# Router products taken from centred tokens, eight router digits beside the strips, 64-row patch transposes, and one state update and one rotation per slot

## What was changed

- The router product is taken from the centred tokens (before the division by the root) into `base` rather than `yraw`, and its sums are multiplied by the roots afterwards, in one link of the router's chain. The products of the first two quarters move into retention; the last pair's products, sums and roots come in another order, and `base` is written after the router's keys.
- Eight digits, not five, are asked beside the strips (`FIRST_ASKING`, `NEARLY`); the first layer norm of the next pair moves behind the remaining digits in the FFN.
- A patch transpose of 128 rows becomes two of 64 rows into two PSUM banks; the patch banks are no longer double-buffered.
- The state is updated once for each slot of 256 tokens (decay per 256, other mask and tables), with one wider product of keys and values.
- The rotation is one DVE instruction over a joined table, not three. The sums of the second layer norm in retention are taken by halves of a quarter.
- In the last pair, the first fills of the FFN move into the end of retention; `LATE_FILLS` shift.

```diff
             def router_product(j, q):
-                pool.wait_ge(s_norm, at(j, NORMS, LQ + q + 1))
-                pool.wait_ge(s_ss, at(j, NORMS, LQ + q + 1))
-                nc.gpsimd.tensor_tensor(quarter(yraw, q), quarter(xn, q),
+                pool.wait_ge(s_cent, at(j, NORMS, LQ + q + 1))
+                pool.wait_ge(s_fin, at(j, LR, 0))
+                nc.gpsimd.tensor_tensor(quarter(base, q), quarter(xn, q),
...
             def base_quarter(j, q):
                 pool.wait_ge(s_norm, at(j, NORMS, LQ + q + 1))
-                pool.wait_ge(s_fin, at(j, LR, 0))
+                pool.wait_ge(s_w, at(j, LQ, q + 1))
...
+            def keys_made(j):
+                pool.wait_ge(s_chain, at(j, NCHAIN, NKEYS))
...
             def retention(j):                               # POOL
...
+                    if t == 8 or t == 13:
+                        router_product(j, t // 5 - 1)
...
                 normalise(j, 1, 1)
+                router_product(j, 2)
                 if is_last(j):
                     root(j, 1, 2)
-                    normalise(j, 1, 2)
+                    router_product(j, 3)
                     root(j, 1, 3)
-                    for q in range(LQ):
-                        router_product(j, q)
+                    keys_made(j)
                     for q in range(LQ):
                         base_quarter(j, q)

             def involution(j):                              # POOL
-                router_product(jn, 0)
-                router_product(jn, 1)
                 root(jn, 1, 2)
+                router_product(jn, 3)
+                root(jn, 1, 3)
                 normalise(jn, 1, 2)
...
                 normalise(jn, 1, 3)
-                router_product(jn, 3)
-                base_quarter(jn, 2)
-                base_quarter(jn, 3)
+                keys_made(jn)
+                for q in range(LQ):
+                    base_quarter(jn, q)

-        SUM_STRIPS = (1, 2, 4, 7)
-        FIRST_ASKING = NG - 5
+        SUM_STRIPS = {1: (0,), 3: (1, 2), 4: (3,)}
+        FIRST_ASKING = NG - 8
-        LATE_FILLS = {1: 4, 2: 5, 5: 6, 6: 7}
-        NEARLY = 5
+        LATE_FILLS = {3: 4, 4: 5, 6: 6, 7: 7}
+        NEARLY = NG - FIRST_ASKING

                         act.wait_ge(s_out, at(j, NSTORED, 0))
-                        act.wait_ge(s_w, at(j, LQ, LQ))
+                        act.wait_ge(s_ss, at(j, NORMS, NORMS))
                         nc.scalar.activation(yraw[:, :, 2 * q:2 * q + 2, :],

             def retention(j):                               # DVE
-                    if k >= 6 and k % 4 == 2 and (k < NSLOT or is_last(j)):
-                        ln_sum(j, 1, k // 4 - 1)
+                    if k >= 4 and k % 2 == 0 and (k < NSLOT or is_last(j)):
+                        ln_half_sum(j, (k - 4) // 4, (k - 4) // 2 % 2)
...
+                    if is_last(j) and k > NSLOT:
+                        router_sum(j, k - NSLOT - 1)
...
                 if is_last(j):
                     centre(j, 1, 3)
                     ln_var(j, 1, 3)
-                    normalise(j, 1, 3)
-                    for q in range(LQ):
-                        router_sum(j, q)
+                    router_sum(j, 2)
+                    normalise(j, 1, 2)
+                    router_sum(j, 3)

             def router_keys(j):
                 dve.wait_ge(s_w, at(j, LQ, LQ))
+                dve.wait_ge(s_rstd, at(j, NORMS, NORMS))
+                roots = st[:, :, 4, :].rearrange("p q (u c) -> p u q c", u=2)
+                link(j, nc.vector.tensor_tensor(wt[:, :, 1:COLS].rearrange("p u (q c) -> p u q c", q=LQ),
+                                                wraw[:, :, :].rearrange("p u (q c) -> p u q c", q=LQ), roots, ALU.mult))

             def ffn(j, more):                               # DVE
                 for n in range(NEARLY + 1 if more else 0, NREQ):
                     router_step(j, n)
-                    if more and n in sums:
-                        ln_sum(nx, 0, sums[n])
-                    if more and sums.get(n) == 3:
-                        centre(nx, 0, 3)
-                    if more and n in variances:
-                        ln_var(nx, 0, variances[n])
+                    if not more and n == 0:
+                        normalise(j, 1, 3)
+                if more:
+                    ln_sum(nx, 0, 0)
+                    ln_sum(nx, 0, 1)
                 router_select(j)
                 if more:
                     first_state(nx)
+                    ln_sum(nx, 0, 2)
+                    ln_var(nx, 0, 0)
+                    ln_sum(nx, 0, 3)
+                    centre(nx, 0, 3)
                 for r in range(AHEAD if more else LR):
                     result(j, r)
+                    if more and r + 1 < LQ:
+                        ln_var(nx, 0, r + 1)

             def involution(j):                              # PE
-                        pe.wait_ge(s_patch, at(j, NG, g - 1))
+                        pe.wait_ge(s_patch, at(j, NG, g))
                         for b in range(WB):
-                            last = nc.tensor.transpose(p_patch[g % 2][0:K, 128 * b:128 * b + 128],
-                                                       xblk[:, b, HS * g:HS * g + nh + 2, :].rearrange("p r s -> p (r s)"),
-                                                       const("ident"))
+                            for u in range(2):
+                                us = slice(64 * u, 64 * u + 64)
+                                last = nc.tensor.transpose(p_patch[0:K, b, u, :],
+                                                           xblk[us, b, HS * g:HS * g + nh + 2, :].rearrange("p r s -> p (r s)"),
+                                                           const("ident")[us, us])

             def keys_values(j, t):                          # PE
-                for c in range(2):
-                    for u in range(2):
-                        last = mm(ps[64 * u:64 * u + 64, 3, 64 * c:64 * c + 64],
-                                  src[:, 1, c, 64 * u:64 * u + 64],
-                                  V[:, t % VRING, c, 64 * u:64 * u + 64], start=True, stop=True)
+                for u in range(2):
+                    us = slice(64 * u, 64 * u + 64)
+                    mm(ps[us, 3, 0:128].rearrange("p (c d) -> p c d", c=2), src[:, 1, 0, us],
+                       V[:, t % VRING, 0:1, us].broadcast_to([128, 2, D]), start=True, stop=False)
+                for u in range(2):
+                    us = slice(64 * u, 64 * u + 64)
+                    last = mm(ps[us, 3, 64:128], src[:, 1, 1, us], V[:, t % VRING, 1, us], start=False, stop=True)

             def rotate(j, t):                               # DVE
-                nc.vector.tensor_tensor(to1, src, table(cos_t, 4), ALU.mult)
-                nc.vector.tensor_tensor(halves(to2, 0), halves(src, 1), table(sin_t, 2), ALU.mult)
-                nc.vector.tensor_tensor(halves(to2, 1), halves(src, 0), table(sin_t, 2), ALU.mult).then_inc(s_rot, 1)
+                nc.vector.tensor_tensor(terms[:, 2 * ring:2 * ring + 2, :].rearrange("p t (g n) -> p t g n", g=4),
+                                        src.unsqueeze(1).broadcast_to(shape),
+                                        trig[:, :, 2 * t:2 * t + 2, :].rearrange("p t c n -> p t (c n)")
+                                        .unsqueeze(2).broadcast_to(shape), ALU.mult).then_inc(s_rot, 1)

             def states(j, t):                               # DVE
-                for c in range(2):
-                    ch = 2 * t + c
-                    dve.wait_ge(s_state, at(j, CH + 1, ch + 1))
-                    nc.vector.scalar_tensor_tensor(P[:, ch % PRING, :], P[:, (ch - 1) % PRING, :], GAMMA ** 128.0,
-                                                   ps[:, 3, 64 * c:64 * c + 64], ALU.mult, ALU.add).then_inc(s_state, 1)
+                dve.wait_ge(s_state, at(j, NSLOT + 1, t + 1))
+                now = 2 * t % PRING
+                nc.vector.scalar_tensor_tensor(P[:, now:now + 2, :],
+                                               P[:, (2 * t - 1) % PRING:(2 * t - 1) % PRING + 1, :].broadcast_to([128, 2, D]),
+                                               GAMMA ** 256.0, ps[:, 3, 0:128].rearrange("p (c d) -> p c d", c=2),
+                                               ALU.mult, ALU.add).then_inc(s_state, 1)

             def retention(j):                               # PE
+                    if k > NSLOT and is_last(j):
+                        for n in (2 * (k - NSLOT) - 2, 2 * (k - NSLOT) - 1):
+                            fill(j, 1, n, pa[:, n % 2, :], ahead=1)
```

More of the change, by code:

```diff
@@ L43, in _layout @@
     at = 0
-    for name, n in (("ident", 128), ("cmask", 128), ("tri", 128), ("ones", 128), ("ymask", 64),
+    for name, n in (("ident", 128), ("cmask", 256), ("tri", 128), ("ones", 128), ("ymask", 64),
                     ("tmask", HS * WS), ("sel", 3 * PR * PC), ("blocks", 128),
@@ L65, in small_constants @@
     put("ident", 128, np.eye(128))
```

(103 more changed lines are left out.)

## The program it belongs to

```python
def tower(x, cls_tok):
    h = concat([cls_tok, involution(x)])          # (8, 4097, 64)
    n = layernorm(h)
    Q, K, V = rotate(n @ W_Q), rotate(n @ W_K), n @ W_V
    h = h + ((Q @ K.T) * decay) @ V               # decay[n, m] = 0.96875 ** (n - m), n >= m
    n = layernorm(h)                              # (h - mean) / sqrt(var + eps)
    weights = n @ wr + br                         # one number for each token
    sel = top_k(weights, 2048)[:2047]
    y = (gelu(n[sel] @ w1 + b1) @ w2 + b2) * weights[sel]
    return h + n + zeros.at[sel].set(y)
```

## The kernel as it stood

| | us |
|---|---|
| median of 3 timed runs (684.4 to 685.47) | 684.97 |
| the profiled execution, its own time | 681.22 |
| span of the profiled execution | 679.4 |
| PE busy (mean granted clock 0.94 of full speed) | 559.8 |
| DVE busy | 511.9 |
| POOL (GpSimd) busy | 361.3 |
| ACT (ScalarE) busy | 339.3 |
| last stage, 598 to 622: PE busy, granted clock 0.79 | 14.21 of 24 |
| last stage, 622 to 630: PE busy, granted clock 0.50 | 3.60 of 8 |
| last stage, 660 to 675: PE busy, granted clock 1.00 | 13.12 of 15 |

### Profiler output for the unedited kernel

One profiled execution on the slowest core, in us unless ns is written; L12 is line 12 of the kernel. 1 busy time (PEld: TensorE's weight loads), 2 busy tenths in 40 slices (PEclk: granted clock), 3 DMA queues, 4 the chain that ended last, 5 costly groups with the idle time before them and its releaser, 6 DMA issues. The chain is left out here.

```text
span 679.4 us, 21481 instructions
## 1 busy us (share of the span) xinstructions
PE 559.8 (82%) x8664; PEld 440.5 (65%) x8664; DVE 511.9 (75%) x1179; ACT 339.3 (50%) x652; POOL 361.3 (53%) x255
## 2 busy tenths in 40 slices
PE   3982379999887989899887989899878998874686
PEld 1662268767766768757766777767666777753565
DVE  1442858967888889966888789966898789877666
ACT  3742324457566724466466734376557622343334
POOL 0001835789327545899127455899039346889000
PEclk9997589999998999999898999999998999977769
DMA  6316201001170511001161411002160410000005
GB/s 198 143 70 127 63 25 65 2 2 50 50 153 23 136 33 66 2 2 60 50 143 64 95 33 64 3 2 70 57 126 2 95 33 3 2 2 1 1 2 124
DMA packets 77669, 38.09 MB, mean 56 GB/s; under 512 B 69382, under 2 KB 76166, under 8 KB 76294
## 3 DMA queue, kind: packets, MB, share of 16 engines
q1 hardware_dynamic: 77314, 36.02, 20.4%
q10 hardware_dynamic: 260, 0.72, 0.3%
HBM read 19.95 MB, written 16.78 MB: 54 GB/s over the span
## 5 line engine op out<-in xcount | busy, mean ns | idle before, releaser
L486 POOL TENSOR_TENSOR st<-st,half 128x16 f32<-128x16 f32 x32 | 96.2, 3009 | 18.3 <-DVE st L780 17.9
L513 POOL TENSOR_TENSOR qk<-terms 128x256 f32<-128x256 f32 x64 | 46.7, 729 | 106.3 <-DVE terms L972 104.9
L715 ACT ACTIVATE terms<-ps,b1t 128x512 f32<-128x512 f32 x128 | 80.6, 682 | 36.8 <-PE ps L1478 36.8
L481 POOL TENSOR_TENSOR xn<-X,st 128x1024 f32<-128x1024 f32 x23 | 43.7, 1900 | 92.1 <-DVE st L773 92.1
L672 ACT ACTIVATE V<-pa 128x256 f32<-128x256 f32 x61 | 23.4, 384 | 130.4 <-DVE terms L972 107.3
L1478 PE MATMUL ps<-xT,w1t 64*128 64x256 f32 x512 | 80.1, 436 | 0.0
L1510 PE MATMUL pa<-w2t,terms 128*64 128x64 f32 x2048 | 77.0, 230 | 0.0
L808 DVE TENSOR_TENSOR taps<-ps,cst 126x320 f32<-126x320 f32 (+1 forms) x104 | 45.6, 479 | 41.1 <-PE ps L1305 40.8
L1510 PEld LDWEIGHTS pa<-w2t,terms 128*64 128x64 f32 x2048 | 74.2, 146 | 0.0
L1344 PE MATMUL pa<-wproj,xT 64*128 64x192 f32 x488 | 56.9, 350 | 20.7 <-ACT V L672 19.0
L970 DVE TENSOR_TENSOR terms<-pa,cos_t 128x512 f32<-128x512 f32 x61 | 42.2, 691 | 21.9 <-PE pa L1344 18.6
(11 more groups left out here) (178 smaller groups left out, 1240.2 us busy)
## 6 DMA issues: line engine op xcount, KB each, us to landing
X<-h_scratch SPq DMA_DIRECT2D x32, 256.0 KB, 4.8
out_dram<-yraw SPq DMA_DIRECT2D x32, 256.0 KB
h_scratch<-strip SPq DMA_DIRECT2D x48, 160.0 KB, 1.8
sq<-in_x_dram SPq DMA_DIRECT2D x7, 1024.0 KB, 5.0
yraw<-in_x_dram SPq DMA_DIRECT2D x1, 1024.0 KB, 7.1
cos_t<-in_position_tables_dram SPq DMA_DIRECT2D x1, 1024.0 KB, 6.1
sin_t<-in_position_tables_dram SPq DMA_DIRECT2D x1, 1024.0 KB, 8.1
cst<-in_small_constants_dram ACTq DMA_DIRECT2D x1, 695.5 KB
```

The source lines that it names most:

```text
L481: nc.gpsimd.tensor_tensor(quarter(xn, q), quarter(X, q), each_feature(stat(q, 1)), ALU.subtract).then_inc(s_cent, 1)
L486: nc.gpsimd.tensor_tensor(st[:, q, 4, :], st[:, q, 3, :], half[:, 0:2 * CQ], ALU.pow).then_inc(s_rstd, 1)
L513: nc.gpsimd.tensor_tensor(o[:, :, 0, :, :], a[:, :, 0, :, :], b[:, :, 0, :, :], ALU.subtract)
L715: nc.scalar.activation(hid[:, k % 2, h, :, :], ps[:, 2 * (k % 2):2 * (k % 2) + 2, 256 * h:256 * h + 256], ACT.Gelu_apprx_tanh, bias=b1t[:, ...
```

## Forecast, written ahead of the run

The last pair's serial chain was taken as decisive. Terms of minus 17 (last pair), minus 3 (strips), minus 3 (retention) and plus 5 us (layer norm beside the FFN) summed to minus 18: 667 us, 8 times in 10 between 655 and 676.

## Measured

Slower: a run takes 2.4% more time than it did.

The changed kernel takes 701.07 us (median of four; 697.95 to 701.38) against 684.68 us of the kernel before beside it: ratio 1.0238, 95% interval 1.0203 to 1.0273. It is 2.4% slower; 667 us had been predicted. The profiled execution took 701.38 us, its span is 699.6 us.

The account below looks back on a forecast made before the run.

Parts of the forecast that it names:

- Beside the FFN, the next pair's first normalisation "some 2 us later", plus 5 us for three pairs: FFN stages: next pair's first normalisation some 2 us later, its sums following the digits; fills wait: plus 5 us, three pairs.
- The last pair, minus 17 us: Last pair's serial chain: no roots needed for products, POOL quiet beside keys; first count some 17 us earlier, near 611 to 613.
- From the first count to the last read of the FFN's result, "hardly shortens": End of the last pair: the 44 us from first count to last read of the FFN's result hardly shorten.
- Retention, minus 3 us: Retention slots: each gains about 0.3 us of DVE, but POOL takes two more products there; minus 3 us.
- Start and strips, minus 3 us: Patch strips: halved transposes may save 0.3 of 0.66 us a strip, eight asking strips going to DVE; minus 3 us in all.
- The way named for a slower end: POOL's products stretch eight slots of each retention by 1 us, delayed layer norms cost 5 us a pair: 712 us; slower 0.04.

## Review

### Why the prediction was wrong

The main cause of the 20 us is the FFN stage of the first three pairs: it grew from 48.8 to 59.3 us, 31.4 us in all (the last pair gave 12.4 us back), because the change put the next pair's layer-norm sums behind the router's last digits on DVE, while ACT's program has the squares that need them ahead of the GELUs (the FFN's activation) of slots 4 to 7. ACT, TensorE and DVE then waited for one another in a ring, twice in each stage (ACT idle 6.82 and 7.98 us, TensorE 6.08 and 6.06 us). With the squares alone moved to slots 7 to 10, the same late sums gave 677.22 us; with the first three sums and the first variance alone put back among the digits, 672.51 us; with DVE's order of before and five digits beside the strips, 666.9 us, against 701.07 us for the whole change.

- **Beside the FFN, the next pair's first normalisation "some 2 us later", plus 5 us for three pairs: this step failed.** It began 8.1 us later, measured from the stage's first matmul, and the three stages lost 31.4 us. The prediction followed the layer norm's own chain (sum, centre, square, variance, root) to the fills of slot 8, and took the FFN itself, up to that slot, to run on meanwhile. It did not ask what stands behind a waiting square in ACT's program. Behind it stood the GELUs, behind these the last count, behind that the selection and the third sum: the delay fed itself. The wait that the prediction had in mind, at slot 8 only, is what the run with later squares shows. There the first normalisation did begin only 2.2 us later than before the change (26.6 against 24.4 us after the first matmul); TensorE waited 9.11 us at slot 8 of the first stage, and the stages took 52.0 us, 3.2 us more than before. About 1.0 us of this also stands with DVE's order of before, so some 2.2 us a stage, 6.6 us in all, are left for the late sums and the later squares: near the 5 us forecast. The forecast term was right for a late result alone and put the work held up behind it at nothing.
- **The last pair, minus 17 us: right in kind, too large.** The last pair became 12.4 us shorter. From the start of the last rotation to the first count taken, 39.7 us became 28.7 us (629.37 less 589.66, and 651.50 less 622.77), 11 us of the 17 forecast. The key chain fell as foreseen: its seven links take 0.20 to 0.26 us each with POOL quiet. Two things were missed, which no run tested alone. DVE takes two router sums and a half sum ahead of the last centring, so the last variance sum ends 17.9 us after the start of the last rotation and not 14.5. And the first count's operand was ready at 647.71, but TensorE reached that count at 651.25, because its first FFN outputs had waited for GELUs behind the last square (ACT idle 4.77 us there, its first GELUs at 639.32), the same kind of wait as in the main cause.

The start of the last rotation before the change, and the changed kernel's DVE and TensorE at that place, from their timelines (the first wait of TensorE is put down to "issue" there; that it was for the GELUs is read from their times):

```profile
589.66 0.69 DVE L970 TENSOR_TENSOR terms<-pa,cos_t 128x512 f32<-128x512 f32 x1
```

```profile
622.77 1.22 DVE L978 TENSOR_TENSOR terms<-pa,trig 128x1024 f32<-128x1024 f32 x1
...
639.45 1.22 DVE L791 TENSOR_REDUCE st<-yraw 128x16 f32<-128x1024 f32 x1 [1.12 <-ACT yraw L668]
...
645.07 0.23 DVE L1090 TENSOR_TENSOR key<-key,wt 128x66 int32<-128x66 int32 x1
...
647.08 0.63 DVE L1122 TENSOR_REDUCE part<-qk 128x14 bf16<-128x462 f32 x1
...
651.50 0.18 DVE L1129 TENSOR_SCALAR banks<-banks 128x14 f32<-128x14 f32 x1 [1.94 <-PE banks L1251]
```

```profile
640.67 0.42 PE L1528 MATMUL pa<-b_split,ones_b 128*64 128x256 bf16 x2 [3.43 <-issue]
640.85 1.95 PE L1537 MATMUL pa<-w2t,terms 128*64 128x64 f32 x32
...
651.25 0.20 PE L1251 MATMUL banks<-part,ones_b 128*64 128x14 bf16 x2
```

- **From the first count to the last read of the FFN's result, "hardly shortens": near.** 44.0 us before (673.38 less 629.37) and 42.0 us after (693.54 less 651.50).
- **Retention, minus 3 us: wrong in sign.** The first three retentions took 6.1 us more. With the single update of the state (0.28 us), the one-piece rotation (1.21 to 1.23 us) and the half sums most slots became shorter and some longer: slot 11, for one, went from 4.07 to 3.21 us, slot 5 from 3.13 to 3.43 us. But POOL's second product, just added there, held a small DVE instruction for 2.29 us and made slot 14 5.98 us long. With that product alone moved behind the last slot, the kernel took 691.34 us and retentions were 63.4 to 63.6 us, 0.6 to 0.8 us each below the kernel before: 2.1 us in three of the 3 us forecast. So the collision of that product with DVE, which the forecast of minus 3 us did not hold, turned the sign. The first retention also lost 1.2 us in its first two slots (7.3 us after 6.1), where TensorE's granted clock was 0.50 and then 0.62, and 0.76 and then 1.00 in the kernel before; what set it stays open.
- **Start and strips, minus 3 us: right in kind, too small.** They gave 2.3 and 2.6 us, 4.9 us in all. That the asking strips are DVE's fits: with five digits in place of eight the strips are 1.5 to 2.2 us shorter each. What the halved patch transposes gave of this no run isolates.
- **The way named for a slower end** had the delayed layer norms at 5 us a pair; it was this term, at twice the size (10.5 us a pair), that decided, and not a slow retention, which cost 6.1 us in three pairs. There, one slot of each retention was stretched by 2 us, and not eight by 1 us.

### What to carry to other kernels

When work is put later on one engine, list what waits for it on the engines that take their work in order, and then what stands behind each of those waits: the cost is that of the work behind, not of the late result. If one of the instructions behind leads back to the engine that was reordered, the delay feeds itself. An instruction that consumes a late result belongs behind the work that is ready, as the four squares here, whose move by three slots was worth 24 us.

### What the hardware showed that was not expected

- A DVE tensor_scalar on 128x16 values in SBUF lasts 0.17 us, but 2.29 us when it starts 0.1 us after a POOL tensor_tensor of 2.36 us: it ends with it. The reductions beside POOL keep their 1.21 us. In the kernel before, a DVE tensor_tensor on 128x66 values, both inputs in SBUF, lasted 2.30 us beside POOL and takes 0.23 us after the change, with POOL quiet. The Trainium skill (SBUF — State Buffer, "Who interferes with whom") says that a tensor_scalar in a two-port mode, and a tensor_tensor with both inputs in SBUF, contend with GpSimd for a shared port pair, and that whoever issues first has the pair for the whole instruction while the other blocks. The trace agrees as far as it goes: the tensor_scalar ends at 135.98 and POOL's instruction at 135.95; which mode it ran in no trace shows.
- TensorE's granted clock fell behind each stop of the ring. The windows of the changed kernel (length, busy time of each engine, clock) ahead of the first stop, in it and behind it:

```profile
189.50:202.50 13.00, 11.73 (x199) 8.99 (x196) 8.14 (x27) 6.48 (x13) 0.00 (x0) 1.00 0.86 166
202.50:208.40 5.90, 0.03 (x2) 0.03 (x4) 3.50 (x5) 2.30 (x4) 3.80 (x2) 0.83 0.21 46
208.40:212.50 4.10, 4.10 (x44) 3.16 (x46) 0.00 (x0) 2.56 (x5) 0.00 (x0) 0.50 0.01 4
```

  After 5.90 us with 0.03 us of matmuls, the clock is 0.50, the lower of its two levels (1.2 GHz), and eight FFN matmuls take 2.08 us and not 1.13. Behind the second stop it is 0.50 as well (221.20 to 226.50). In the first two large groups alone each stop thus costs 1.8 us beyond its own length (1.92 and 2.08 us for groups that take 1.10 and 1.13 us at full clock).
